# Four output slots, and stores and node loads moved from ScalarE's queue to SP's

**Trace summary.** How to read it: one execution, slowest core, us unless ns; L and a number is a source line. 1 busy time by engine, 2 the same in 40 slices (tenths; PEclk the granted TensorE clock), 3 DMA queues, 4 the chain that set the end, 5 groups by cost and what they waited for, 6 DMA issues and landing times.

```text
span 686.1 us, 16325 instructions
## 1 busy us (share of the span) xinstructions
PE 597.4 (87%) x3661; PEld 472.9 (69%) x3723; DVE 568.8 (83%) x1489; ACT 574.5 (84%) x1330; POOL 450.1 (66%) x596
## 2 busy tenths in 40 slices
PE   1059999897999989998899979999799999899997
PEld 0048777676777767776777767777677777777785
DVE  6579898897888968898799879899789989889884
ACT  0976998996889878988898978998799899899992
POOL 1768767766776757677577666867567767667420
PEclk9999999998999989999999999999999999999999
DMA  6575777776777766786777757777577678665323
GB/s 202 156 193 138 225 242 228 222 230 200 226 219 219 247 181 207 232 239 189 221 223 216 247 180 235 228 232 226 172 249 237 209 234 249 213 216 176 107 94 143
DMA packets 148369, 142.38 MB, mean 208 GB/s; under 512 B 55375, under 2 KB 93516, under 8 KB 148308
## 3 DMA queue, kind: packets, MB, share of 16 engines
q10 hardware_dynamic: 52338, 99.64, 43.6%
q1 hardware_dynamic: 86562, 22.85, 14.6%
q0 software_dynamic: 9408, 19.29, 9.5%
HBM read 90.51 MB, written 51.20 MB: 207 GB/s over the span
## 4 chain that ended last, share of the span: by engine, by line
DVE 27%; DMA 17%; issue 17%; PE 15%; ACT 13%; ACTq 4%; SPq 3%; POOL 3%; DVEq 1%; POOLq 0%
DMA out<-o_t 15%; DVE stats L487 7%; ACT h_t L819 6%; PE ps_u L943 5%; PE ps_o L954 5%; DVE o_t L674 4%; DVE sel L658 4%; DVE z_t L621 3%; DVE m_lo L628 3%; ACT hT L832 3%; ACT uT L837 2%; DVE stats L573 2%; PE ps_h L936 2%; PE ps_h L928 2%; SPq L336 2%
## 5 line engine op out<-in xcount | busy, mean ns | idle before, releaser
L422 POOL DMA_INDIRECT xs_t<-in_x,pair_t x294 | 286.7, 975 | 84.8 <-issue 67.0
L819 ACT ACTIVATE h_t<-x_t,nbias,rstd 128x128 f32<-128x128 f32 x784 | 320.8, 485 | 2.5 <-DVE nbias L599 1.5
L954 PEld LDWEIGHTS ps_o<-w_sb,uT 128*128 128x128 f32 x1568 | 209.3, 194 | 72.7 <-issue 66.9
L943 PE MATMUL ps_u<-hT,w_sb 128*128 128x512 f32 x392 | 211.5, 622 | 41.7 <-ACT hT L832 41.6
L436 POOL TENSOR_SCALAR z_t<-xs_t,rstd,nbias 128x128 f32<-128x128 f32 x282 | 160.4, 572 | 120.8 <-DVE nbias L599 91.7
L954 PE MATMUL ps_o<-w_sb,uT 128*128 128x128 f32 x1568 | 209.7, 278 | 3.3
L674 DVE TENSOR_TENSOR o_t<-ps_o,x_t 128x512 f32<-128x512 f32 x196 | 133.1, 679 | 91.0 <-DMA out<-o_t 78.0
L487 DVE BATCH_NORM_STATS2 stats<-x_t 128x6 f32<-128x256 f32 x392 | 146.9, 417 | 0.0
L928 PE MATMUL ps_h<-ident,h_t 128*128 128x128 f32 x784 | 120.3, 277 | 19.9 <-issue 19.9
L936 PE MATMUL ps_h<-sel,m_hi 128*128 128x344 f32 (+1 forms) x392 | 126.4, 336 | 10.2 <-DVE m_lo L628 10.2
L832 ACT ACTIVATE hT<-ps_h 128x512 f32<-128x512 f32 x196 | 114.9, 586 | 23.7 <-issue 13.3
(11 more groups left out here) (68 smaller groups left out, 191.4 us busy)
## 6 DMA issues: line engine op xcount, KB each, us to landing
out<-o_t ACTq DMA_DIRECT2D x97, 512.0 KB
x_t<-in_x ACTq DMA_DIRECT2D x91, 512.0 KB, 5.4
ea_t<-in_edge_attr SPq DMA_DIRECT2D x294, 64.0 KB, 2.7
pair_t<-in_pairs SPq DMA_DIRECT2D x294, 1.0 KB
xs_t<-in_x,pair_t POOLq DMA_INDIRECT x294, 4.5
x_t<-in_x SPq DMA_DIRECT2D x6, 512.0 KB, 8.5
x_t<-in_x ACTq DMA_DIRECT2D x2, 256.0 KB, 4.1
out<-o_t ACTq DMA_DIRECT2D x1, 256.0 KB
```

The lines of the kernel that those rows point to most:

```text
L422: pool.indirect_dma_start(out=xs_t[:, p, w, :], out_offset=None, in_=x, in_offset=bass.IndirectOffsetOnAxis(ap=pair_t[:, p, w, 0:1], axis= ...
L819: last = sc.activation(h_t[:, c % H_SLOTS, j, :], x_t[:, c, j, :], ACT.Relu, bias=nbias[:, k, o + j:o + j + 1], scale=rstd[:, k, o + j:o + ...
L943: te.matmul(ps_u[c % 2][:], w1_sb[:], hT[:, c % 4, :], start=True, stop=True).then_inc(psu_ready, 1)
L954: last = te.matmul(ps[:, 128 * j:128 * j + 128], uT[:, c % 4, 128 * j:128 * j + 128], w2_sb[:], start=(j == 0 and not with_b2), stop=(j == ...
```

**Timings so far.**

| | before |
|---|---|
| median of three runs | 688.24 us |
| profiled execution | 687.85 us, span 686.1 us |
| TensorE busy | 597.4 us (87%) |
| VectorE busy | 568.8 us (83%) |
| ScalarE busy | 574.5 us (84%) |
| GpSimd busy | 450.1 us (66%) |
| ScalarE's hardware queue | 99.64 MB, 43.6% of 16 DMA engines' span |
| SP's hardware queue | 22.85 MB, 14.6% |
| additions into `o_t` (196) | first at 52.9 us, last at 681.9 us |

**Computes.**

```python
h = jnp.maximum(_layernorm(x, axis=-1), 0.0)
msg = jax.nn.relu(h[src] + edge_attr)
agg = jax.ops.segment_sum(msg, dst, num_segments=x.shape[0])
h = (1.0 + eps) * h + agg
h = jax.nn.relu(h @ W1 + b1)
out = x + (h @ W2 + b2)
```

**Patch.**

`o_t` gets four pair slots with a semaphore each. The stores, the later node loads and the final wait for the stores are in SP's program and no longer in ScalarE's. SP's edge loads are eight blocks ahead of its step; four pairs are loaded ahead of its pipeline. ScalarE's pipeline ends with its last computing stage.

```diff
+O_SLOTS = 4
+EDGE_LEAD = 8
-ROUNDS = (N_BLOCKS - (U - STORE_LAG)) // U
+ROUNDS = (N_BLOCKS - EDGE_LEAD) // U
-        o_t = sb("o_t", [128, 4, TILES, D], fp32)
+        o_t = sb("o_t", [128, 2 * O_SLOTS, TILES, D], fp32)
-        stored = [sem(f"stored{i}") for i in range(2)]
+        stored = [sem(f"stored{i}") for i in range(O_SLOTS)]
 # SP
+            def store(i, c):
+                k = c // 2 % O_SLOTS
+                sp.wait_ge(o_ready, no(i, c) + 2)
...
+                    sp.dma_start(out[bass.ds(no(i, c) * BLOCK, 2 * BLOCK), :].rearrange("(b p j) f -> p b (j f)", b=2, j=TILES),
+                                  o_t[:, 2 * k:2 * k + 2, :, :].rearrange("p b j f -> p b (j f)")).then_inc(stored[k], 16)
+            def edge_step(i, c, lag):
+                run(lambda i, c: at_least(sp, v_ready, pair_no(i, c) - UP + 1), i, c, lag)
+                run(lambda i, c: load_edges(i, c, pair_t, pairs, pair_loaded), i, c, lag)
+                run(lambda i, c: load_edges(i, c, ea_t, edge_attr, ea_loaded), i, c, lag + ATTR_LAG)
             def step(i, c):
                 if c % 2 == 0:
-                    run(lambda i, c: at_least(sp, v_ready, pair_no(i, c) - UP + 1), i, c)
-                    run(lambda i, c: load_edges(i, c, pair_t, pairs, pair_loaded), i, c)
-                    run(lambda i, c: load_edges(i, c, ea_t, edge_attr, ea_loaded), i, c, ATTR_LAG)
+                    edge_step(i, c, -EDGE_LEAD)
+                    if isinstance(i, int) and i == 0 and X_EARLY + c < U:
+                        load_x(sp, 0, X_EARLY + c)
+                    run(store, i, c, STORE_LAG)
+                    if not (isinstance(i, int) and i * U + c < STORE_LAG):
+                        run(lambda i, c: load_x(sp, i, c), i, c, STORE_LAG - U)
...
-                pipeline(sp, step, ATTR_LAG)
+                for c in range(0, EDGE_LEAD, 2):
+                    edge_step(0, c, 0)
+                pipeline(sp, step, STORE_LAG)
 # VectorE, in add
-                s = c % 4
+                s = c % (2 * O_SLOTS)
-                at_least(dve, stored[s // 2], 16 * (i * (U // 4) + c // 4))
+                at_least(dve, stored[s // 2], 16 * (i * (UP // O_SLOTS) + c // 2 // O_SLOTS))
 # ScalarE: store is gone, and in step and at the end
-                if isinstance(i, int) and i == 0 and c % 2 == 0 and X_EARLY + c < U:
-                    load_x(act, 0, X_EARLY + c)
-                if (c - STORE_LAG) % 2 == 0:
-                    run(store, i, c, STORE_LAG)
-                    if not (isinstance(i, int) and i * U + c < STORE_LAG):
-                        run(lambda i, c: load_x(act, i, c), i, c, STORE_LAG - U)
...
-                pipeline(act, step, STORE_LAG)
-                act.wait_ge(stored[0], 16 * (N_BLOCKS // 4))
-                act.wait_ge(stored[1], 16 * (N_BLOCKS // 4 + 1))
+                pipeline(act, step, RELU_LAG)
```

More of the change, by code:

```diff
@@ L336, in load_edges @@
                     sp.dma_start(tile[:, c // 2, w, :], source[bass.ds(s, WIN_EDGES), :]).then_inc(loaded[c // 2], 16)
+            def store(i, c):
+                k = c // 2 % O_SLOTS
+                sp.wait_ge(o_ready, no(i, c) + 2)
+                if isinstance(i, int) and no(i, c) == LAST - 1:
+                    sp.dma_start(out[(LAST - 1) * BLOCK:LAST * BLOCK, :].rearrange("(p j) f -> p (j f)", j=TILES),
+                                  o_t[:, 2 * k, :, :].rearrange("p j f -> p (j f)")).then_inc(stored[k], 16)
+                    sp.dma_start(out[LAST * BLOCK:NODES, :].rearrange("(p j) f -> p (j f)", j=TILES),
+                                  o_t[LAST_P0:128, 2 * k + 1, :, :].rearrange("p j f -> p (j f)")).then_inc(stored[k], 16)
+                else:
+                    sp.dma_start(out[bass.ds(no(i, c) * BLOCK, 2 * BLOCK), :].rearrange("(b p j) f -> p b (j f)", b=2, j=TILES),
[4 more added lines that the diff above has]
+                run(lambda i, c: load_edges(i, c, ea_t, edge_attr, ea_loaded), i, c, lag + ATTR_LAG)
             def step(i, c):
                 if c % 2 == 0:
-                    run(lambda i, c: at_least(sp, v_ready, pair_no(i, c) - UP + 1), i, c)
-                    run(lambda i, c: load_edges(i, c, pair_t, pairs, pair_loaded), i, c)
-                    run(lambda i, c: load_edges(i, c, ea_t, edge_attr, ea_loaded), i, c, ATTR_LAG)
+                    edge_step(i, c, -EDGE_LEAD)
[4 more added lines that the diff above has]
+                        run(lambda i, c: load_x(sp, i, c), i, c, STORE_LAG - U)
             def in_any_order():
@@ L383, in _ @@
             with sp.If(ordinary(sp) == 0):
-                pipeline(sp, step, ATTR_LAG)
+                for c in range(0, EDGE_LEAD, 2):
+                    edge_step(0, c, 0)
+                pipeline(sp, step, STORE_LAG)
+                for k in range(O_SLOTS):
+                    uses = (N_PAIRS - k + O_SLOTS - 1) // O_SLOTS
+                    sp.wait_ge(stored[k], 16 * (uses + (k == (N_PAIRS - 1) % O_SLOTS)))
             with sp.Else():
@@ L786, in _ @@
             sc = nc.scalar
[L789 to L799, removed]
             def deviations(i, c):
```

**After the run.** Slower: a run takes 9.4% more time than it did.

The changed kernel takes 753.78 us (750.63 to 755.73, four runs) against 688.76 us, the median of four runs of the kernel before: a ratio of 1.094, 95% interval 1.090 to 1.098. It is 65 us slower.

What follows compares the result with a forecast made beforehand. The prediction took SP as the new bound: 5.3 us occupied plus 0.80 of issues, 6.1 us per pair, 3.06 per block; 195 x 3.06 = 597, plus 59, is 656. It predicted 653 us, range 636 to 675.

Steps and rivals of the forecast that it cites:

- VectorE wait 78.0 us for stores: At o_t's two pair slots, VectorE's addition waits 78.0 us on stores; four slots should make this vanish.
- TensorE's 5.88 us per pair: TensorE's pace where nothing held it, 5.88 us per pair; 195 intervals take 573 us, the end would be 632.
- a late SP as the way to a slower kernel: SP's queue needs 0.5 us per pair more, 6.6 in all; edge loads reach GpSimd late, 703 us; slower: 0.07.
- the price of the move on SP: In SP's queue, store and node load issues add 0.80 us to 5.3 occupied, giving 6.1 us per pair.
- 78 us of issuing on ScalarE: On ScalarE, store issue 0.39 us and node load 0.41 us, 0.80 per pair, about 78 us over 98 pairs, go.

**Why the prediction was wrong.**

**The cause.** The change is slower because it puts the stores and node loads on the engine that issues the edge loads, and that engine's instruction stream becomes the slowest part of the kernel: SP needed 7.46 us for a pair of blocks, against 6.45 us per pair in the kernel before and 5.88 us that TensorE needs. SP waited 1.1 us on all others from 100 to 700 us, and 59% of the chain that ended last was SP's. When SP read the window starts once per pair in place of twice, and read them ahead of the store in place of behind it, with the same 122.30 MB in the same queue, the kernel took 635.57 us in place of 753.78. So neither the queue, nor the bytes, nor the extra slots cost the time, but register loads and other instructions of the issuing engine, and the stop at its loop's turn, which was gone in that kernel too. The Trainium skill, "Trainium Kernel Development and Optimization", Key Constraints, says that DMAs issued from several engines run on the same 16 DMA engines, and that issuing from several engines only saves the sequencer's issue time. This case agrees: with 122.30 MB in one queue the kernel could take 635.57 us, and the 65 us that the change cost were the issuing sequencer's time.

**What was right.** The prediction said that two slots make VectorE wait 78.0 us for stores, and that four would remove this. With four slots alone, every transfer issued where it had been, the kernel took 655.4 us, ratio 0.950, and no addition waited for a store. It also said that TensorE's 5.88 us per pair is the floor, about 632 us; with SP relieved as just told the kernel came to 635.57 us and TensorE had 79% of the chain. And it named SP as the next limit, and a late SP as the way to a slower kernel: 6.6 us per pair and 703 us, by edge loads that come late for GpSimd. SP was later than that, and what came late was the stores: from 100 to 700 us VectorE waited 139.6 us for them, and no engine for an edge load.

**The step that failed** is the price of the move on SP. The prediction took SP as occupied 5.3 us per pair by the edge loads, read from a stretch of the kernel before, and added the two issues as ScalarE showed them, 0.39 and 0.41 us: 6.12 us per pair and 656 us. SP needed 7.46 us per pair, 1.34 more, and three terms of about the same size make that up:

- The register load behind the store. In the pair looked at closely it took 1.50 us, not 0.67, so 0.83 us more. The 5.3 us held a part of this: 6 of the 31 register loads in the 100 us that it was read from were slow too (1.7 to 2.0 us), behind stores that ScalarE had issued. In the changed kernel 11 of the 12 pairs of a round have one. With it the edge loads took about 5.77 us per pair (7.03 between two turns, less the 1.26 of the next term), 0.45 over the forecast's figure.
- The issues bring instructions with them, for the wait and for addresses: from the end of the edge loads to the end of the node load's issue SP took 1.26 us (348.33 to 349.59), not 0.80, so 0.46 more.
- At each turn of its loop, every twelve pairs, SP stood still for 3.9 to 5.0 us; with the slow instructions right after it that is 0.43 us per pair of the round (7.46 less 7.03). The kernel before had no such stop, so none of its rows could give this term. Why it came is open.

Over the 80 pairs between 100 and 700 us (600 / 7.46) the 1.34 us come to some 108 us, where the forecast of 653 missed by 101.

**A wait that was read too simply.** The prediction took VectorE's waits on stores as something that more slots cure wherever the stores are issued. In the changed kernel these waits nearly doubled, 78.0 to 147.0 us, with twice the slots, because the issuer was late. Slots hide the landing of a store; they don't hide an issuer that is slower than the pipeline.

**ScalarE's part.** The prediction counted 78 us of issuing on ScalarE. The kernel with four slots and ScalarE's issuing took 655.4 us, and the one without it, with SP relieved, 635.57. They differ by 20 us, and in SP's program too, so no run prices ScalarE's issuing alone; nothing near 78 us came back with it.

**What to carry to other kernels.**

Before an issue is moved to an engine that "does nothing", add up that engine's whole instruction time per step, from a stretch in which it waits for nothing: register loads, address and wait instructions, not the length of the DMA issues alone. A register load that is fast in that stretch can be slow behind a store. Time that the engine waits today is its only reserve. Then look at the turn of its loop in the new program's own trace, since here the old one did not show it. Where the engine does become the limit, look first for register loads to share and to place ahead of a store.

**What the runs showed of the hardware.**

A load of three registers from SBUF took 0.66 to 0.68 us in all 98 places where it stood ahead of the stores. Right behind a store it was slow: with one register load per pair, 83 of 98 took over 1 us, median 1.54 and at most 2.13. In the traces of all six kernels, each register load of over 1 us began within 2.5 us of the end of a store's issue. The node load between them is not needed for it (1.44 us behind a store alone), and behind a node load with no store about, the register load was not slowed (0.67 us). In the kernel before, one that began about 0.6 us after the issue of ScalarE's store had ended took 1.8 us, so it need not be SP's own queue. What the store holds that the register load needs was not tried. The Trainium skill, "DMA: Bandwidth & Descriptors", Latency and other measured facts, gives a floor of about 600 ns for a `tensor_load`; the shortest here took 662 ns.

A loop's turn can cost an engine 3.9 to 5.6 us, and the kernel before need not show it. SP's turns stopped so in the changed kernel and with the node loads back on ScalarE, where the instruction queue moved 74 packets in the run, and not in the other four kernels, where it moved 49. That the turn waits for instructions fits these counts and is not shown; the length of SP's own loop does not order the runs (315 and 350 recorded instructions with the stop, 267 and 336 without).
